# New orders of work for every engine of an attention and FFN kernel

**Trace summary.** The page is one execution under the profiler, slowest core; times in us unless marked ns, Lnnn a source line. Parts: engine busy times, 40 slices in busy tenths (PEclk is TensorE's granted clock), DMA queues, the critical chain, the costliest instruction groups (busy, mean ns, idle before and its releaser), DMA issues.

```text
span 321.3 us, 6227 instructions
## 1 busy us (share of the span) xinstructions
PE 291.2 (91%) x2100; PEld 240.0 (75%) x2100; DVE 275.0 (86%) x628; ACT 180.1 (56%) x385; POOL 156.1 (49%) x186
## 2 busy tenths in 40 slices
PE   3899599998999999999999999799999999688764
PEld 2787496776796798889888987687878778476564
DVE  7897987999979999999999998977895777886782
ACT  8370167856658746765575658465266764333521
POOL 7529503333155518353844465452633481874660
PEclk9999857999999999999999999999999999989989
DMA  6996441435624461364155213700000010010000
GB/s 206 335 242 224 150 137 67 131 76 196 160 43 137 153 131 35 111 192 98 36 180 166 53 36 104 199 18 16 2 18 3 3 35 0 1 35 16 1 18 33
DMA packets 31311, 30.51 MB, mean 95 GB/s; under 512 B 2336, under 2 KB 31016, under 8 KB 31280
## 3 DMA queue, kind: packets, MB, share of 16 engines
q1 hardware_dynamic: 30992, 29.85, 32.0%
q10 hardware_dynamic: 288, 0.26, 0.3%
HBM read 19.34 MB, written 10.50 MB: 93 GB/s over the span
## 4 chain that ended last, share of the span: by engine, by line
PE 72%; DVE 16%; issue 4%; ACT 3%; POOL 2%; DMA 1%; SPq 0%; ACTq 0%; DVEq 0%
PE ffn_bank L1946 15%; PE ffn_bank L1975 11%; PE scoresT_bank L1855 10%; PE scores_bank L1834 10%; PE mix_bank L1873 9%; PE ffn_bank L1822 5%; PE mix_bank L1910 4%; DVE neg_max L1221 4%; PE mix_bank L1815 3%; PE ffn_bank L1960 2%; PE mix_bank L1886 2%; DVE hT_lo L1349 1%; DVE h_small L1271 1%; DVE max_parts L1231 1%; DMA x_all<-in_x 1%
## 5 line engine op out<-in xcount | busy, mean ns | idle before, releaser
L1221 DVE TENSOR_REDUCE neg_max<-scores_bank 128x2 f32<-128x512 f32 x128 | 85.4, 682 | 7.7 <-PE scores_bank L1834 6.9
L787 ACT ACTIVATE probs<-scoresT_bank 128x512 f32<-128x512 f32 x128 | 74.7, 600 | 27.0 <-PE scoresT_bank L1855 21.4
L1834 PE MATMUL scores_bank<-kT,qT 98*128 98x256 f32 x256 | 56.8, 317 | 2.1 <-DVE neg_max L1221 1.7
L1855 PE MATMUL scoresT_bank<-qT,kT 100*128 100x256 f32 x256 | 55.8, 311 | 0.6 <-ACT probs L787 0.6
L1834 PEld LDWEIGHTS scores_bank<-kT,qT 98*128 98x128 f32 x256 | 41.8, 201 | 10.6 <-DVE neg_max L1221 5.4
L1855 PEld LDWEIGHTS scoresT_bank<-qT,kT 100*128 100x128 f32 x256 | 41.0, 197 | 9.5 <-issue 4.9
L594 POOL TENSOR_TENSOR h<-h,h_abs 128x256 f32<-128x256 f32 (+1 forms) x48 | 34.5, 726 | 23.8 <-DVE h L1342 23.4
L1946 PE MATMUL ffn_bank<-wgu_hi,zT_hi 128*128 128x512 f32 (+1 forms) x96 | 38.1, 397 | 4.9 <-DVE h L1342 2.2
L580 POOL TENSOR_TENSOR h<-h,h_small 128x704 f32<-128x704 f32 (+2 forms) x18 | 23.7, 1321 | 28.6 <-DVE h L1297 28.6
L574 POOL TENSOR_TENSOR h<-h,h_small 128x704 f32<-128x704 f32 (+2 forms) x18 | 22.5, 1256 | 30.6 <-DVE h_small L1281 28.9
L839 ACT ACTIVATE h<-ffn_bank 128x256 f32<-128x256 f32 (+1 forms) x48 | 17.5, 365 | 34.5 <-PE ffn_bank L1946 34.1
(11 more groups left out here) (108 smaller groups left out, 619.2 us busy)
## 6 DMA issues: line engine op xcount, KB each, us to landing
kT<-key_terms SPq DMA_DIRECT2D x24, 256.0 KB
qT<-query_terms SPq DMA_DIRECT2D x48, 128.0 KB, 3.0
ctx_in<-in_ctx SPq DMA_DIRECT2D x8, 256.0 KB, 3.7
x_all<-in_x SPq DMA_DIRECT2D x8, 256.0 KB, 3.9
key_terms<-k_lo SPq DMA_DIRECT2D x8, 256.0 KB, 3.4
key_terms<-k_hi SPq DMA_DIRECT2D x8, 256.0 KB, 2.4
query_terms<-q_lo SPq DMA_DIRECT2D x8, 256.0 KB, 2.9
query_terms<-q_hi SPq DMA_DIRECT2D x8, 256.0 KB, 3.1
```

Source lines behind the costliest of these rows:

```text
L787: nc.scalar.activation(probs[:, hd % PROBS, :, :].rearrange("p t i -> p (t i)"), bank[:, :], ACT.Exp).then_inc(free, 1)
L1221: nc.vector.tensor_reduce(neg_max[:, :, hd], bank[:, :].rearrange("p (t j) -> p t j", j=S), AX.X, ALU.max, negate=True).then_inc(free, 1)
L1834: mm = nc.tensor.matmul(bank[:, t * S:(t + 1) * S], qT[b.odd][0:K_MAX, hd, t * P:(t + 1) * P], kT[b.odd][0:K_MAX, hd // 2, :], start=True, ...
L1855: mm = nc.tensor.matmul(bank[:, t * S:(t + 1) * S], kT[b.odd][0:K_EXP, hd // 2, t * P:(t + 1) * P], qT[b.odd][0:K_EXP, hd, :], start=True, ...
```

**Timings so far.**

| quantity | value |
|---|---|
| median of 3 runs | 322.1 us (322.04 to 323.11) |
| the profiled execution's own time | 323.13 us |
| its span | 321.3 us |
| busy share of the span: PE, DVE, ACT, POOL | 91%, 86%, 56%, 49% |
| mean granted TensorE clock | 0.968 |
| chain that ended last: PE, DVE, issue, ACT, POOL | 72%, 16%, 4%, 3%, 2% |
| HBM traffic | 19.34 MB read, 10.50 MB written |

**Computes.**

```python
x = x + _L0_xattn_ref(_layernorm(x), ctx_1024, ctx_1024, mask_BxS2_ff1, L0_xattn_W_o)
x = x + _L0_ffn_ref(_layernorm(x), L0_ffn_w_gate, L0_ffn_w_up, L0_ffn_w_down)
# attention, per batch and head: softmax(q k^T / sqrt(16) - bias) v, then @ W_o
# fp4_linear(x, w): both operands go through
def fp4_quant_dequant(x):
    xb = x.reshape(shape[:-1] + (shape[-1] // BLOCK, BLOCK))
    scale = jnp.maximum(jnp.max(jnp.abs(xb), axis=-1, keepdims=True) / 6.0, jnp.float32(1e-12))
    xn = xb / scale
    idx = jnp.searchsorted(_MID, jnp.abs(xn))
    return (_GRID[idx] * jnp.sign(xn) * scale).reshape(shape)
# ffn: fp4_linear(silu(fp4_linear(x, w_gate)) * fp4_linear(x, w_up), w_down)
```

**Modification.** No instruction's arithmetic is changed. The call lists of all five instruction streams are put in another order in the start, in the step and in the end, and the four ring lists follow. In the start the first transfer is now x of batch 0, the gate weights come before the context, and four of the twenty warm groups stand ahead of the first transposes. In the step, the heads of the scores computed one step ahead go up to 12 (before: 9), one `h_transposes` moves over the step boundary, and the order within the step is new. In the end, the last batch's small pieces are interleaved differently. Calls under `if s == 99`, which never ran, are dropped. The diff below is cut to the ring of the scores, the start of the DMA queue and of PE, the step on PE, and of DVE a part of the start and the end; the lists of ACT and POOL are changed in the same manner.

```diff
-SCORES_FIRST = [*uses(0, "scores", range(0, 11)), (0, "max_t", 0), *uses(0, "scores", range(11, 16)),
+SCORES_FIRST = [*uses(0, "scores", range(0, 12)), (0, "max_t", 0), *uses(0, "scores", range(12, 16)),
     *uses(1, "scores", range(0, 3)), (0, "max_t", 1), *uses(1, "scores", range(3, 9)), (1, "max_t", 0),
-    *uses(1, "scores", range(9, 16)), (1, "max_t", 1), *uses(2, "scores", range(0, 8)), (2, "max_t", 0),
-    *uses(2, "scores", range(8, 10))]
-SCORES_USES = [*uses(2, "scores", range(10, 16)), *uses(1, "scores", range(0, 3)), (2, "max_t", 1),
-    *uses(1, "scores", range(3, 8)), (1, "max_t", 0), *uses(1, "scores", range(8, 10))]
-SCORES_LAST = [*uses(6, "scores", range(10, 16)), (6, "max_t", 1), *uses(7, "scores", range(0, 11)),
-    (7, "max_t", 0), *uses(7, "scores", range(11, 16)), (7, "max_t", 1)]
+    *uses(1, "scores", range(9, 16)), (1, "max_t", 1), *uses(2, "scores", range(0, 10)), (2, "max_t", 0),
+    *uses(2, "scores", range(10, 13))]
+SCORES_USES = [*uses(2, "scores", range(13, 16)), (2, "max_t", 1), *uses(1, "scores", range(0, 8)), (1, "max_t", 0),
+    *uses(1, "scores", range(8, 13))]
+SCORES_LAST = [*uses(6, "scores", range(13, 16)), *uses(7, "scores", range(0, 3)), (6, "max_t", 1),
+    *uses(7, "scores", range(3, 9)), (7, "max_t", 0), *uses(7, "scores", range(9, 16)), (7, "max_t", 1)]
...
             def first_steps():
+                x_load(of[0])
+                gate_or_up_load(0)
+                x_load(of[1])
                 load_ctx(of[0])
                 mask_load()
-                x_load(of[0])
-                x_load(of[1])
-                gate_or_up_load(0)
+                down_load()
+                gate_or_up_load(1)
                 x_load(of[2])
-                gate_or_up_load(1)
-                down_load()
-                keep_k_lo(of[0])
                 keep_k_hi(of[0])
                 bias_keep()
-                keep_q_lo(of[0])
                 keep_q_hi(of[0])
                 load_ctx(of[1])
+                keep_q_lo(of[0])
+                keep_k_lo(of[0])
+                k_rows_hi(of[0])
+                q_rows_hi(of[0])
+                keep_q_hi(of[1])
+                k_rows_lo(of[0])
                 bias_rows(of[0])
-                k_rows_hi(of[0])
-                k_rows_lo(of[0])
-                q_rows_hi(of[0])
                 q_rows_lo(of[0])
+                keep_q_lo(of[1])
+                q_rows_hi(of[1])
+                load_ctx(of[2])
                 bias_rows(of[1])
...
                 mm.then_inc(full, 1)
 
             def first_steps():
-                k_transposes(of[0])
                 warm(0)
-                q_transposes(of[0])
                 warm(1)
                 warm(2)
                 warm(3)
+                k_transposes(of[0])
+                q_transposes(of[0])
                 warm(4)
-                q_transposes(of[1])
                 warm(5)
                 warm(6)
+                warm(7)
                 k_transposes(of[1])
-                warm(7)
+                q_transposes(of[1])
                 warm(8)
                 warm(9)
                 warm(10)
...
             def step(s, *at):
+                for hd in range(0, 2):
+                    run(scores_less_max, at[2], hd)
+                run(h_transposes, at[5], 0, 1)
                 run(values, at[3], 3)
-                run(scores, at[2], 10)
-                for i in range(0, 2):
-                    run(h_transposes, at[5], 0, i)
-                run(scores_less_max, at[2], 0)
                 run(z_transposes, at[4])
-                for hd in range(11, 13):
+                run(scores_less_max, at[2], 2)
+                for hd in range(13, 15):
                     run(scores, at[2], hd)
-                run(scores_less_max, at[2], 1)
+                run(scores_less_max, at[2], 3)
+                run(down, at[5], 0)
                 run(out_transposes, at[3], 0)
-                run(scores_less_max, at[2], 2)
-                run(down, at[5], 0)
-                run(scores, at[2], 13)
-                run(scores_less_max, at[2], 3)
+                run(scores, at[2], 15)
+                run(gate_up, at[4], 0, 0)
+                run(scores_less_max, at[2], 4)
                 run(out_transposes, at[3], 1)
-                run(gate_up, at[4], 0, 0)
-                for hd in range(14, 16):
-                    run(scores, at[2], hd)
                 run(gate_up, at[4], 0, 1)
-                run(scores_less_max, at[2], 4)
+                run(max_transposes, at[2], 1)
                 run(att_transposes, at[3])
+                run(scores_less_max, at[2], 5)
+                for hd in range(0, 2):
+                    run(scores, at[1], hd)
                 run(gate_up, at[4], 0, 2)
-                run(scores_less_max, at[2], 5)
-                run(scores, at[1], 0)
-                run(project, at[3], 0)
-                run(scores, at[1], 1)
-                run(scores_less_max, at[2], 6)
+                run(scores, at[1], 2)
+                for hd in range(6, 8):
+                    run(scores_less_max, at[2], hd)
+                for i in range(0, 2):
+                    run(project, at[3], i)
+                run(h_transposes, at[5], 1, 0)
+                run(scores, at[1], 3)
+                run(values, at[2], 0)
+                run(scores, at[1], 4)
+                run(scores_less_max, at[2], 8)
+                run(h_transposes, at[5], 1, 1)
+                run(k_transposes, at[0])
+                run(scores, at[1], 5)
+                run(gate_up, at[4], 1, 0)
+                for hd in range(6, 8):
+                    run(scores, at[1], hd)
+                run(scores_less_max, at[2], 9)
                 if s == 4:
                     w_transposes(2, 2)
-                run(h_transposes, at[5], 1, 0)
-                run(scores, at[1], 2)
-                run(project, at[3], 1)
-                run(max_transposes, at[2], 1)
-                run(k_transposes, at[0])
-                run(scores_less_max, at[2], 7)
-                run(scores, at[1], 3)
-                run(h_transposes, at[5], 1, 1)
-                run(gate_up, at[4], 1, 0)
-                run(scores, at[1], 4)
-                run(values, at[2], 0)
-                run(scores, at[1], 5)
-                run(scores_less_max, at[2], 8)
-                run(scores, at[1], 6)
                 run(down, at[5], 1)
-                for hd in range(9, 11):
-                    run(scores_less_max, at[2], hd)
+                run(scores_less_max, at[2], 10)
                 run(q_transposes, at[0])
-                run(scores, at[1], 7)
                 run(scores_less_max, at[2], 11)
+                run(max_transposes, at[1], 0)
+                run(scores, at[1], 8)
                 run(values, at[2], 1)
-                for hd in range(12, 14):
-                    run(scores_less_max, at[2], hd)
+                run(scores_less_max, at[2], 12)
+                run(scores, at[1], 9)
+                run(scores_less_max, at[2], 13)
                 run(gate_up, at[4], 1, 1)
                 run(scores_less_max, at[2], 14)
-                run(max_transposes, at[1], 0)
-                run(scores, at[1], 8)
                 run(gate_up, at[4], 1, 2)
+                run(scores, at[1], 10)
                 run(scores_less_max, at[2], 15)
-                run(scores, at[1], 9)
                 run(values, at[2], 2)
-                if s == 99:
-                    z_last_transposes(0)
-                    z_last_transposes(1)
+                for hd in range(11, 13):
+                    run(scores, at[1], hd)
+                run(h_transposes, at[4], 0, 0)
 
...
-                negated(w_quant(0))
-                w_plus(0)
                 minus(w_quant(0))
-                inverse(w_quant(2))
-                for hd in range(0, 4):
-                    maximum(of[0], hd)
+                scale(w_quant(2))
                 k_lo(of[1])
-                for hd in range(4, 9):
+                for hd in range(0, 9):
                     maximum(of[0], hd)
                 maxima_hi(of[0], 0)
-                negated(w_quant(2))
-                maxima_lo(of[0], 0)
                 for hd in range(9, 11):
                     maximum(of[0], hd)
-                k_lo(of[2])
-                for hd in range(11, 15):
+                maxima_lo(of[0], 0)
+                inverse(w_quant(2))
+                negated(w_quant(1))
+                maximum(of[0], 11)
+                statistics1(of[3])
+                q_lo(of[2])
+                for hd in range(12, 16):
                     maximum(of[0], hd)
-                negated(w_quant(1))
-                maximum(of[0], 15)
                 maximum(of[1], 0)
                 maxima_hi(of[0], 1)
-                w_lo(0, 0)
                 maximum(of[1], 1)
                 maxima_lo(of[0], 1)
+                k_lo(of[2])
                 maximum(of[1], 2)
                 w_plus(1)
```

(216 more changed lines are left out.)

923 lines of the change are left out of this document (395 added, 528 removed).

**Forecast.** The prediction took TensorE to bound the kernel over most of its span. From 322.1 us it took 0 for the steps, 1 and 0.5 us at the start and 2 us at the end: 318.6 us, range 314.0 to 323.5 us.

**Outcome.** New time over old: 0.9839, so faster.

The changed kernel takes 316.68 us as a median of 4 runs (315.46 to 317.47), the kernel before 322.61 us in the same comparison (322.04 to 323.5). The ratio is 0.9839, with a 95% interval of 0.9805 to 0.9873: faster by 1.6%. The profiled execution took 317.47 us with a span of 315.6 us, the mean granted clock went from 0.968 to 0.989, and instructions (6227), matmuls (2100) and bytes moved are the same.

What follows compares the result with a forecast made beforehand.

Steps and rivals of the forecast that it cites:

- TensorE bounds the steady part, the four steps give nothing: Steady steps: PE busy 30.30 us of about 30.5 us, at most 0.2 us to gain each, counted as zero.
- The start: Start of the kernel: about 1 us in the mean from the low clock, 0.5 us from the first transfer.
- x as the first transfer: Start, loads: x of batch 0 goes first, as two other loads ahead began it at 0.72 us; 0.5 us.
- the 3.73 us on the chain: Start: one DVE operation on max_parts stands 3.73 us on the chain, leaving PE too little work before the low clock.
- a chance of one in three: Start: chance that half of the 5.7 us is won by a shrinking gap, about 1 us in the mean.
- The 5.7 us of lost clock time: Start, 40 to 52 us: PE always busy at clock 0.50, 0.50 and 0.57, losing 2.0 + 2.0 + 1.7 us.
- The end: Last 50 us: about 14 us of idle PE if like two windows seen; interleaving small pieces anew gives 2 us.
- a seventh of the idle time there: End: share of the 14 us of idle PE that new interleaving may take, 2 us.
- The strongest way to the slower side: Start: later keys' rows and early warm groups idle PE, clock low longer; 3 us lost, 325 us; slower given 0.22.

**Why the prediction was right, and where its steps were not.**

The main cause: one small DVE operation at the start, a cast of 128x16 numbers, was held in the kernel before until a run of POOL operations beside it had ended, and took 3.73 us; in the changed kernel it took 0.16 us. The new order makes the DVE reciprocal that releases the last of these POOL operations, a product of 2.58 us, only behind the cast. With only that DVE call moved, the kernel before took 316.98 us against 322.18 us; the whole change takes 316.68 us against 322.61 us.

The forecast was 318.6 us in a range of 314.0 to 323.5 us, and faster with a chance of 0.62. Time and direction came out; the parts of the sum did not.

- "TensorE bounds the steady part, the four steps give nothing": this held nearly. PE is busy 30.50 us of 30.50 us in the step after, and 30.30 us before, and two steps need 60.63 us after against 61.13 us before. The term put at zero was worth about 0.25 us a step, 1 us for four if the others are alike.
- The start was given 1 us for the clock and 0.5 us for x as the first transfer. It brought 6.6 us, by the start of the first `add_down` (116.91 against 110.33 us), and 6.0 us with the old step and end behind the new start (110.91 us). This is the term that was mis-sized. The prediction had the right row, the 3.73 us on the chain, but took it only as the cause of the low clock, and gave the relief a chance of one in three instead of looking at what held the operation. POOL's rows answer that: the cast ended 0.04 us behind POOL's product, and the change moves the reciprocal that releases the product behind the cast.
- The loss had two parts. With three warm groups in the idle stretch, the clock stayed at 1.00 and the cast took 3.36 us: 319.84 us against 322.18 us, so the clock was worth 2.3 us. With the cast let through as well (the DVE call moved instead), the kernel took 316.98 us, 2.9 us less. The 5.7 us of lost clock time was too large a bound for what the clock alone could give: once PE ran at full clock, DVE was busy 4.00 of 4.00 us in three windows running, and set the pace. It was also read from an execution with a mean clock of 0.968; other runs of the same kernel had 0.984 to 0.989 and took 320.28 to 321.37 us.
- x as the first transfer: it was issued at 0.73 us instead of 1.68 us, but the kernel with one DVE call moved keeps the old order of loads and is as fast as the changed kernel, so no gain of it is resolved.
- The end was given 2 us for interleaving the last pieces. It brought none, and by the traces it lost: from the fifth `add_down` to the last it took 142.0 to 143.2 us in three traces with the new step and end, and 139.6 to 140.7 us in five with the old. In whole times, the new step and end with the old start took 324.29 us against 321.59 us, and the new start with the old step and end took 316.29 us, where the whole change takes 316.68 us. The end was not tried without the step. The prediction took a seventh of the idle time there for time that an order could take back, and no row stood behind that share.
- The strongest way to the slower side, keys' rows that come later, four warm groups spent early and a longer low clock: the first scores began earlier, at 24.41 us against 25.48 us. PE did idle 2.15 us of the 4 us from 12 us on, but the granted clock stayed at 1.00 there.

So the start was counted 4.5 us too low (1.5 against 6.0), and the rest about 2 us too high. The gain forecast was 3.5 us and the gain measured 5.9 us. That the time fell within 1.9 us of the measured 316.68 us is in part luck: the two errors had opposite signs, and the kernel before, which the sum started from, was measured at 322.1 us first and at 322.61 us in the comparison.

With that one call moved back in the changed kernel, the cast took 2.33 us and the kernel 319.98 us, 3.3 us over the changed kernel. That is the same cause from the other side; the hold there is shorter, as the cast came when the last of POOL's products was already under way and waited only for its rest. When the cast in the kernel before was replaced by a reduce of 0.16 us, the next DVE operation, a TENSOR_SCALAR of 128x88 numbers, took 3.67 us in its place until the same product had ended, and the time stayed (321.75 against 321.59 us). So it is the work on POOL that holds, and not the cast that is slow.

What stays open: which of the changed calls lengthen the end; why the new step and end cost 0.8%, or 2.6 us, with the old start, and only 0.4 us, within the intervals, with the new one; and when exactly DVE gets in between two POOL operations.

**What to carry to other kernels.**

When a tiny operation on the chain of waits has a long duration, look for an engine whose operation ends in the same moment, and try moving what releases that one. Of a stretch at low clock, the lost clock time is only a bound; the windows show which engine would take over. A trace is one execution, so compare its mean clock with that of the other runs before a low stretch in it is given a price. When every list of a kernel is changed at once, run the new start with the old rest and the reverse, since a gain and a loss may hide in one number.

**What the runs showed of the hardware.**

- A CAST or TENSOR_SCALAR of at most 128x88 numbers on VectorE (DVE) took 2.33 to 3.74 us beside back-to-back GpSimd (POOL) work, against 0.16 and 0.19 us where they were not held, and in five kernels ended within 0.06 us of the end of GpSimd's product (36.57 and 36.53 us, 35.61 and 35.57, 33.23 and 33.20, 36.97 and 36.93, 36.09 and 36.03). A TENSOR_REDUCE of 128x16 numbers passed beside the same work in 0.16 us.
- The hold outlasted single GpSimd instructions: in the kernel before it ran from 32.84 us through the rest of two pairs of TENSOR_SCALAR and a whole product of 2.58 us. In the kernel with the call moved, a cast that began at 32.00 us was through at 32.39 us, as one GpSimd pair ended (32.36 us) and the next one had been taken up. Why it got in there and not in the kernel before isn't shown.
- The same 3.00 us of idle PE did not always cost the same clock. In the kernel before the granted clock was 0.50 from 38 to 51 us; with the new step and end behind the old start it was 0.50 only from 39 to 42 us, and the means from 36 to 44 us were 0.85 and 0.73. The Trainium skill, page "TensorE: Matmul & The Clock Gate", section "What's actually happening", says that the gate lets pass half of the pulses unless PE has been busy; both levels are in these windows.
- It differs between executions of one kernel too: 18 runs of the kernel before had mean granted clocks of 0.963 to 0.989. And much shorter waits can stand before a fall. Behind a wait of 1.02 us at 36.67 us, the new start with the old step went to 0.50 from 40 to 42 us, while the changed kernel, with a wait of 1.01 us at 36.88 us, stayed at 1.00.
